# Strassen-like q/k projections of a transformer layer: seven block products combined with three additions instead of five, squares added by another engine

## The chip, the cores and the metric

The kernel runs on one core of a Trainium2 chip. The core has a matrix engine (TensorE, PE), three engines for elementwise work (VectorE or DVE, ScalarE or ACT, GpSimd or POOL) and a queue that issues transfers (SyncE, SP). Each engine works through its own instructions in order and waits for the others by semaphores. The metric is the device time of one launch in microseconds (us), median over the runs.

## The reference

One layer over x of 2 batches x 512 tokens x 512 columns, all in float32:

```python
q = hidden_states @ Wq + bq          # 512 -> 4096 = 32 heads x 128
k = hidden_states @ Wk + bk
v = hidden_states @ Wv + bv
q = rms_norm(q, gq); k = rms_norm(k, gk)      # over all 4096 columns
attn = softmax(q k^T / sqrt(128)) per head
x = layernorm(x + (attn @ v) @ Wo + bo)
gate, up = lora(x, gate_w, ...), lora(x, up_w, ...)     # 512 -> 1376, rank 16
x = layernorm(x + lora(silu(gate) * up, down_w, ...))   # 1376 -> 512
```

## The kernel before

**Precision.** Each float32 operand of a matmul is split into a high part (rounded to the matmul's format by a copy, mostly on ACT) and a low part (operand minus high part, mostly on DVE). One product is three matmuls: high x high, high x low, low x high.

**Stages.** (1) q and k are computed for all heads, transposed (head column by token), and stored to a scratch tensor in DRAM, while the sums of their squares are collected for the norm; (2) for each batch, attention over 32 heads (scores, softmax, transposes, values) and a merge, which multiplies the heads' outputs with Wo in eight steps of four heads; (3) the feed-forward part. In the merge each step needs two 512 KB slabs of Wo split on DVE (`split_wo(p, slabs)`): slab 0 into w_hi[0]/w_lo[0], slab 1 into qk_hi[0]/qk_lo[0]. A slab's buffer is free when PE has used the heads before (oT_used).

**The first stage** is the one that the change rewrites. A unit n is a pair of heads: units 0 to 15 for k, 16 to 31 for q. Its weight slab (512 x 256) is four blocks of 256 x 128, A11, A12 (head 0) and A21, A22 (head 1) in `ws_stage`; the tokens are four blocks of 256 x 512, B11, B21 (batch 0) and B12, B22 (batch 1). The four results C11, C21, C12, C22 (128 x 512 each) take seven block products instead of eight, from four sums of weight blocks (S1 to S4, `combine`, four DVE operations per unit) and four differences of token blocks (`x_sum`, once). A product P1 to P7 is six matmuls of 128 x 128 by 512. After a product comes its combination: some products go on accumulating in the PSUM bank of an earlier one, others are added by DVE, and what leaves PSUM through ACT gets the bias on the way.

Before, bank A holds P1 (evicted as C11's share), then P1 + P6, then + P7, then + P5; P3, P4 and P2 have banks of their own. DVE makes five additions per unit: u2_add (P1 + P6 + P3 into u_buf), c21_add (bank A + P4), u3_sub (takes bank A from u_buf), c11_add, c12_add. P7 waits for u2_add and P5 for u3_sub, because the next product goes into the bank that they read.

Each engine's order is written out by hand as `period(...)`, one call per unit, in loops of two units. The later products of unit n - 1 stand in period n. ACT makes the high parts of the weight blocks and sums (`high_a`, `high_a22` and two pairs of sums), four evictions, and the square of each result; POOL adds the squares into `acc` (`add_square`); DVE makes the low parts (`low_a`, `low_a22` and two pairs of sums); SP loads a slab two units ahead and stores four results. Unit 0 stands apart: its operands come straight after the loads, and all the differences of token blocks are made there on DVE, two of the low parts on POOL.

The sums over q for batch 1 (`sum_q(1)` on PE, then `rms_root(1)` on ACT, then `rq_scales(1)` on DVE) stand between the first two merge steps of batch 0. In the merge of batch 1, the LoRA factors `la`, `lb` of the feed-forward part are split (`split_lora`), folded into its weights (`fold_gu`) and x1, the layer's middle result, is transposed (`transpose_x1`, `x1T_high`, `x1T_low`).

## Time and profile before

| | us |
|---|---|
| median of 3 runs (lowest, highest) | 1422.52 (1419.12, 1423.66) |
| the profiled execution | 1419.37 |
| its span, first to last instruction | 1417.5 |
| PE busy | 1356.3 (96%) |
| DVE busy | 1125.1 (79%) |
| ACT busy | 844.1 (60%) |
| POOL busy | 554.3 (39%) |

Busy shares are means over stages with different limits; what bounds a stage is read from that stage. Matmuls overlap, so a matmul's duration (about 0.39 us) is longer than the distance to the next (about 0.23 us). Two operations that follow each other on DVE or ACT overlap by a little as well. Each row of the trace has its start, its duration, engine, source line, output <- inputs and shapes; in brackets the idle time of the engine before it, and what ended that.

### The profile page before, as it was taken

Reading aid. Unit: us, or ns where it says so; the run is one execution under the profiler, and the core shown is the slowest. Engines: PE = TensorE matmul, PEld = TensorE weight load, DVE = VectorE, ACT = ScalarE, POOL = GpSimd, SP = SyncE. Lnnn points to the kernel's source line nnn. Section 1 sums busy time; section 2 is a strip of 40 time slices with the busy share of each in tenths; the row PEclk is TensorE's granted clock in tenths of the full one; section 3 lists DMA queues with packets and bytes.
Section 4 is the critical chain, followed back from the end, with each engine's and each line's share of the span. In section 5 each row is a group of like instructions: output and inputs, shape, how many; then the busy total and the mean of one; then the engine's idle time right before and its main releaser. Section 6 shows DMA issues by size and latency. Waiting matters only on the chain.

```text
span 1417.5 us, 25123 instructions
## 1 busy us (share of the span) xinstructions
PE 1356.3 (96%) x7147; PEld 1144.5 (81%) x7147; DVE 1125.1 (79%) x2362; ACT 844.1 (60%) x1610; POOL 554.3 (39%) x637
## 2 busy tenths in 40 slices
PE   6999999999999999999989899999999989999998
PEld 5777777777788888888868688888888878888886
DVE  7999999999888888888767688888888867554324
ACT  5666666666777777777522477777777623232222
POOL 2455455554533233323356323332333366322212
PEclk8999999999999999999999999999999999999999
DMA  4444445444422232222324223222322252412002
GB/s 129 141 145 158 141 162 158 141 151 151 136 74 74 74 89 74 74 74 81 113 76 132 82 77 86 75 73 75 88 74 67 70 173 89 162 36 65 12 1 89
DMA packets 95012, 139.59 MB, mean 98 GB/s; under 512 B 8608, under 2 KB 47216, under 8 KB 94976
## 3 DMA queue, kind: packets, MB, share of 16 engines
q1 hardware_dynamic: 94336, 137.05, 30.8%
q0 software_dynamic: 640, 2.10, 0.4%
q8 instruction: 18, 0.29, 0.1%
q14 instruction: 18, 0.15, 0.0%
HBM read 101.37 MB, written 37.75 MB: 98 GB/s over the span
## 4 chain that ended last, share of the span: by engine, by line
PE 72%; DVE 17%; issue 7%; DMA 2%; ACT 1%; DVEq 1%; SPq 0%; POOL 0%; ACTq 0%
PE bank L1501 16%; PE bank L1503 15%; PE bank L1502 15%; PE bank L1666 8%; PE bank L1646 4%; PE bank L1642 4%; PE bank L1641 4%; DVE comb L1146 3%; DVE comb L1143 2%; PE bank L1543 2%; PE bank L1545 1%; PE bank L1544 1%; DVE c_out L1199 1%; DVE ws_lo L1152 1%; DVE u_buf L1184 1%
## 5 line engine op out<-in xcount | busy, mean ns | idle before, releaser
L846 ACT ACTIVATE slots<-slots,neg_max,rq 128x512 f32<-128x512 f32 x256 | 208.5, 815 | 107.2 <-POOL neg_max L593 104.9
L1323 DVE TENSOR_TENSOR pT_lo<-bank,pT_hi 128x512 fp32r<-128x512 f32 x256 | 176.3, 689 | 87.2 <-ACT pT_hi L852 87.2
L545 POOL TENSOR_TENSOR acc<-acc,slots 128x512 f32<-128x512 f32 x128 | 172.4, 1347 | 179.3 <-ACT slots L755 172.6
L1305 DVE CUSTOM_DVE_ANT_0 slots<-bank,rk_rows 128x512 f32<-128x512 f32 x256 | 175.4, 686 | 1.3 <-issue 1.3
L852 ACT ACTIVATE pT_hi<-bank 128x512 fp32r<-128x512 f32 x256 | 144.8, 591 | 50.2 <-PE bank L1666 48.5
L1543 PE MATMUL bank<-xc_hi,ws_hi 128*128 128x512 f32 x320 | 129.8, 406 | 30.9 <-DVE u_buf L1184 21.9
L555 POOL TENSOR_TENSOR qk_lo<-kbuf,qk_hi 128x512 fp32r<-128x512 f32 x64 | 82.6, 1290 | 170.0 <-ACT qk_hi L764 170.0
L1666 PE MATMUL bank<-ident,slots 128*128 128x128 f32 x1024 | 143.9, 273 | 2.9 <-DVE slots L1318 2.9
L593 POOL TENSOR_TENSOR neg_max<-row_max,neg_rq 128x1 f32<-128x1 f32 x256 | 52.2, 204 | 241.6 <-DVE row_max L1305 241.4
L1666 PEld LDWEIGHTS bank<-ident,slots 128*128 128x128 f32 x1024 | 121.7, 141 | 21.0 <-DVE slots L1318 3.8
L755 ACT ACTIVATE slots<-c_out 128x512 f32<-128x512 f32 x128 | 80.3, 628 | 81.9 <-DVE c_out L1191 42.2
L1642 PE MATMUL bank<-w_hi,xT_lo 128*128 128x256 f32 x512 | 127.3, 282 | 0.0
L1641 PE MATMUL bank<-w_hi,xT_hi 128*128 128x256 f32 x512 | 126.9, 281 | 0.0
L1545 PE MATMUL bank<-xc_hi,ws_lo 128*128 128x512 f32 x320 | 126.3, 395 | 0.0
L1544 PE MATMUL bank<-xc_lo,ws_hi 128*128 128x512 f32 x320 | 126.1, 394 | 0.0
L1501 PE MATMUL bank<-qk_hi 128*128 128x512 f32 x256 | 117.7, 460 | 3.9 <-DVE qk_lo L1265 3.7
L1318 DVE TENSOR_SCALAR slots<-slots,inv_sum 128x512 f32<-128x512 f32 x256 | 115.1, 492 | 3.5
L1543 PEld LDWEIGHTS bank<-xc_hi,ws_hi 128*128 128x128 f32 x320 | 60.8, 190 | 56.4 <-DVE c_out L1180 32.5
L1501 PE MATMUL bank<-pT_hi,w_hi 128*128 128x512 f32 x256 | 101.6, 397 | 2.6 <-DVE pT_lo L1323 2.5
L1503 PE MATMUL bank<-qk_hi,qk_lo 128*128 128x512 f32 x256 | 102.0, 398 | 0.0
L1642 PEld LDWEIGHTS bank<-w_hi,xT_lo 128*128 128x128 f32 x512 | 96.9, 189 | 5.2
L1641 PEld LDWEIGHTS bank<-w_hi,xT_hi 128*128 128x128 f32 x512 | 96.5, 188 | 5.6
(196 smaller groups left out, 3580.5 us busy)
## 6 DMA issues: line engine op xcount, KB each, us to landing
kq_scratch<-c_out SPq DMA_DIRECT2D x128, 256.0 KB, 2.0
w_stage<-wv SPq DMA_DIRECT2D x32, 512.0 KB, 3.8
kbuf<-kq_scratch SPq DMA_DIRECT2D x64, 256.0 KB, 2.9
qbuf<-kq_scratch SPq DMA_DIRECT2D x64, 256.0 KB, 2.7
w_stage<-wo SPq DMA_DIRECT2D x32, 512.0 KB, 3.4
ws_stage<-wk SPq DMA_DIRECT2D x16, 512.0 KB, 4.0
ws_stage<-wq SPq DMA_DIRECT2D x16, 512.0 KB, 4.0
gu_stage<-gate_w SPq DMA_DIRECT2D x5, 512.0 KB, 4.1
```

The source lines that it names most:

```text
L545: nc.gpsimd.tensor_tensor(total, total, slots[:, 4 + j, :], ALU.add).then_inc(added[j], 1)
L846: nc.scalar.activation(slots[:, s, :], slots[:, s, :], ACT.Exp, bias=neg_max[:, s:s + 1], scale=rq[:, TC * b + c:TC * b + c + 1], accum_ou ...
L852: nc.scalar.activation(pT_hi[:, j % 2, :], bank[2 + j % 2][:, :], ACT.Copy).then_inc(pT_hi_ready, 1)
L1305: nc.vector.tensor_tensor_reduce(out=slots[:, s, :], in0=bank[s_banks[c]][:, :], in1=rk_rows[b][:, :], scale=1.0, scalar=FLOAT_MIN, op0=AL ...
L1323: nc.vector.tensor_tensor(pT_lo[:, j % 2, :], bank[2 + j % 2][:, :], f(pT_hi[:, j % 2, :]), ALU.subtract).then_inc(pT_ready, 1)
L1501: nc.tensor.matmul(dst, a[0], b_[0], start=first, stop=False)
L1502: nc.tensor.matmul(dst, a[0], b_[1], start=False, stop=False)
L1503: return nc.tensor.matmul(dst, a[1], b_[0], start=False, stop=last)
L1543: nc.tensor.matmul(dst, a[0], hi[:, k, :], start=first and k == 0, stop=False, skip_group_check=True)
L1641: nc.tensor.matmul(dst, xT_hi[:, k, at:at + P], w_hi[0][:, k, :], start=k == 0, stop=False)
L1642: nc.tensor.matmul(dst, xT_lo[:, k, at:at + P], w_hi[0][:, k, :], start=False, stop=False)
L1666: last = nc.tensor.transpose(bank[2 + j % 2][:, c * P:(c + 1) * P], slots[:, TC * e + c, j * P:(j + 1) * P], ident[:, :])
```

## The change

- **Combination.** Bank A holds P1 (evicted to C11), then P1 + P6 (evicted to C21, u2_evict), then + P5, then + P3, which is C12 (c12_evict). Bank D holds P7 (evicted to C22, p7_evict), then + P4. DVE makes three additions: c21_add (bank D), c22_add (bank A after P5, before P3), c11_add (P2).
- **Order on PE** in period n: P1(n), P5(n-1), P7(n), P2(n), P3(n-1), P6(n), P4(n).
- **Squares.** DVE adds them to acc, in all units but for the last two additions of the last unit, which stay on POOL. POOL has no other work in the stage.
- **Unit 0** is computed by eight plain products, without sums or differences. Its loads come in smaller pieces and first; the differences of token blocks are needed from unit 1 on. All low parts of the tokens are on DVE.
- **SP**: the slab load stands behind two stores.
- **Merges.** Batch 0: rms_root(1) and rq_scales(1) go behind four more steps. Batch 1: la is split in three parts that stand between splits of Wo; fold_gu, the transposes of x1 and what hangs on them move one merge step back; three steps' loads of Wo are issued ahead of the loads of x1.

In order of the code (shortened):

```diff
@@ SP @@
+            sp.dma_start(ws_stage[0][:, 0:2, :], wk_v[:, 0:2, 0:W2]).then_inc(first_w_in, 16)
+            sp.dma_start(xraw[:, 1, 0, :], xT_v[:, 0, 0:S]).then_inc(first_x_in, 16)
+            sp.dma_start(xraw[:, 1, 1, :], xT_v[:, 1, 0:S]).then_inc(xb_in[1], 16)
+            sp.dma_start(ws_stage[0][:, 2:4, :], wk_v[:, 2:4, 0:W2]).then_inc(slab_in[0], 16)
             load_xb(0, 0, 1)
-            load_slab(0, wk_v, 0, 0)
-            load_xb(1, 0, 0)
             load_xb(2, 1, 0)
...
                 n = PAIRS * kind + p
+                if before is not None:
+                    store_c(JC21, n - 1, 1 - r, *before)
+                if before is not None:
+                    store_c(JC22, n - 1, 1 - r, *before)
                 if ahead is not None:
                     load_slab(n + 2, ahead[0], ahead[1], r)
...
-                load_wo(b, 2)
+                for p in range(2, 5):
+                    load_wo(b, p)
                 if b == NB - 1:
-                    sp.wait_ge(la_ready, 2)
+                    sp.wait_ge(la_ready, 6)
@@ POOL @@
-            period(0, 0, None, None)
-            period(0, 1, None, 0)
...
             k_low(0, 0)
@@ ACT @@
+            def evict(j, src, i, r, kind, p, done, out_, count):
+
+                act.wait_ge(done, count)
+                stored(j, i, r)
+                bias = b_kq[:, bass.ds(4 * p + 2 * (j % 2) + kind, 1)] if j < 2 else bias_of(kind, p, j % 2)
+                nc.scalar.activation(c_out[r][:, j, :], bank[src][:, :], ACT.Identity, bias=bias).then_inc(out_, 1)
...
+                    high_a(n + 1, *following)
+                if before is not None:
+                    square(JC21, n - 1, 1 - r)
+                p1_evict(n, i, r, kind, p)
                 if following is not None:
+                    high_s23(n + 1, following[1])
+                p7_evict(n, i, r, kind, p)
...
+                    square(JC22, n - 1, 1 - r)
+                    c12_evict(n - 1, i0, 1 - r, kind0, p0)
+                    square(JC12, n - 1, 1 - r)
                 if sums is not None:
                     rk_sqrt(sums)
+                u2_evict(n, i, r, kind, p)
                 square(JC11, n, r)
+                if following is not None:
+                    high_s14(following[1])
+                    high_a22(n + 1, following[1])
...
-                    rms_root(1)
                     act.wait_ge(oT_used, 4)
                     act.wait_ge(x_in, 16)
                     for i, k in enumerate(XT_ORDER):
                         oT_high_four(2 + i)
                         xT_high(k)
+                    rms_root(1)
@@ DVE @@
+            def c22_add(n, r):
+                dve.wait_ge(p5_done, n + 1)
+                dve.wait_ge(p7_out, n)
+                out_ = c_out[r][:, JC22, :]
+                nc.vector.tensor_tensor(out_, bank[A_BANK[r]][:, :], out_, ALU.add).then_inc(c22_ready, 1)
...
+                total = acc[:, 2 * kind + j // 2, :]
+                nc.vector.tensor_tensor(total, total, slots[:, 4 + j, :], ALU.add).then_inc(added[j], 1)
...
-                    rq_scales(1)
                     for i in range(KC):
                         split_wo(2 + i)
                         xT_low(i)
+                    rq_scales(1)
                     rk_inverse(1)
...
+                    def split_la(i):
+                        split_lora(la[:, i:i + 1, :], la_f[:, i:i + 1, :], 2, D, 2 * i, la_ready)
                     split_wo(2, (0,))
                     dve.wait_ge(la_in, 48)
-                    split_lora(la, la_f, 2, D, 0, la_ready)
+                    split_la(0)
                     split_wo(2, (1,))
+                    split_la(1)
+                    split_wo(3, (0,))
+                    split_la(2)
+                    split_wo(3, (1,))
                     dve.wait_ge(lb_in, 48)
                     split_lora(lb, lb_f, 1, W2, 0, lb_ready)
-                    split_wo(3, (0,))
+                    split_wo(4)
                     fold_gu(0, W2, FIRST_FOLD)
-                    split_wo(3, (1,))
+                    split_wo(5, (0,))
                     gu_low(0, 0, P)
                     gu_low(0, 1, P)
@@ PE @@
+            def plain(w_at, x, lows, dst, first, done=None):
+
+                hi, lo = x
+                for k in range(2):
+                    a = ws_hi[0][:, w_at + k, :], ws_lo[0][:, w_at + k, :]
+                    pe.wait_ge(xb_ready[lows[k]], 1)
+                    nc.tensor.matmul(dst, a[0], hi[:, k, :], start=first and k == 0, stop=False, skip_group_check=True)
+                    nc.tensor.matmul(dst, a[0], lo[:, k, :], start=False, stop=False, skip_group_check=True)
...
+            def p3(n, r):
+                pe.wait_ge(c22_ready, n + 1)
+                product(3, r, bank[A_BANK[r]][:, :], False)
...
+                product(1, r, bank[A_BANK[r]][:, :], True)
                 if before:
+                    p5(n - 1, 1 - r)
...
+                product(7, r, bank[D_BANK[r]][:, :], True)
...
+                    p3(n - 1, 1 - r)
...
+                pe.wait_ge(p1_out, n)
                 product(6, r, bank[A_BANK[r]][:, :], False)
...
+                pe.wait_ge(ws_a22, n + 1)
+                pe.wait_ge(p7_out, n)
+                product(4, r, bank[D_BANK[r]][:, :], False)
```

DVE, one period of the loop over k, before. `comb` holds the sums of weight blocks, `ws_lo` low parts, `c_out` results, `u_buf` the buffer of u2_add; in brackets the semaphores of the wait.

```order
L1174 TENSOR_TENSOR u_buf<-bank,u_buf 128x512 [waits p3_out,p6_done]
L1143 TENSOR_TENSOR comb<-ws_stage 128x256 [waits slab_in1]
...
L1148 TENSOR_TENSOR comb<-ws_stage,comb 128x256 [waits combined]
L1167 TENSOR_TENSOR ws_lo<-comb,ws_hi 128x512 [waits ws_hi_s13]
L1152 TENSOR_TENSOR ws_lo<-ws_stage,ws_hi 128x512 [waits ws_hi_a]
L1180 TENSOR_TENSOR c_out<-bank,c_out 128x512 [waits p4_out,p7_done]
L1184 TENSOR_TENSOR u_buf<-u_buf,bank 128x512 [waits u2_part]
L1157 TENSOR_TENSOR ws_lo<-ws_stage,ws_hi 128x256 [waits ws_hi_a]
L1162 TENSOR_TENSOR ws_lo<-comb,ws_hi 128x512 [waits ws_hi_s24]
L1191 TENSOR_TENSOR c_out<-bank,c_out 128x512 [waits p1_out,p2_done]
L1199 TENSOR_TENSOR c_out<-bank,u_buf 128x512 [waits squared2]
```

The same period on DVE in the changed kernel, with its own line numbers (L1159 is c21_add, L1165 c22_add, L1171 c11_add, L1181 the addition of a square to acc).

```order
L1159 TENSOR_TENSOR c_out<-bank,c_out 128x512 [waits u2_out,p4_done]
L1181 TENSOR_TENSOR acc<-acc,slots 128x512 [waits added1,squared0]
L1128 TENSOR_TENSOR comb<-ws_stage 128x256 [waits slab_in1]
...
L1133 TENSOR_TENSOR comb<-ws_stage,comb 128x256 [waits combined]
L1165 TENSOR_TENSOR c_out<-bank,c_out 128x512 [waits p7_out,p5_done]
L1137 TENSOR_TENSOR ws_lo<-ws_stage,ws_hi 128x512 [waits ws_hi_a]
L1142 TENSOR_TENSOR ws_lo<-ws_stage,ws_hi 128x256 [waits ws_hi_a]
L1152 TENSOR_TENSOR ws_lo<-comb,ws_hi 128x512 [waits ws_hi_s14]
L1181 TENSOR_TENSOR acc<-acc,slots 128x512 [waits added0,squared1]
L1171 TENSOR_TENSOR c_out<-bank,c_out 128x512 [waits p1_out,p2_done]
L1147 TENSOR_TENSOR ws_lo<-comb,ws_hi 128x512 [waits ws_hi_s23]
L1181 TENSOR_TENSOR acc<-acc,slots 128x512 [waits added2,squared3]
```

Two operations on u_buf are gone, and four additions to acc have come (the fourth, the square of C12, follows the last row).

Before, ACT at the same place, from the high parts of the token differences to the eviction of P1 of unit 0 (L735):

```order
L694 ACTIVATE xc_hi<-traw 128x1024 [waits t_ready] x4
L700 ACTIVATE ws_hi<-ws_stage 128x512 [waits slab_in1,bias_ready]
L713 ACTIVATE ws_hi<-comb 128x512
L703 ACTIVATE ws_hi<-ws_stage 128x256
L728 ACTIVATE u_buf<-bank,bk_c 128x512 [waits p3_done]
L707 ACTIVATE ws_hi<-comb 128x512 [waits combined]
L735 ACTIVATE c_out<-bank,b_kq 128x512 [waits p1_done]
```

ACT at the start of the changed kernel, from the biases to the eviction of P1 of unit 1 (the last row, L711 waiting for p1_done). L711 is `evict`, L729 `square`, L674 the high part of a block of tokens.

```order
L711 ACTIVATE c_out<-bank,b_kq 128x512 [waits p1_done,bias_ready]
L711 ACTIVATE c_out<-bank,b_kq 128x512 [waits p7_done]
L686 ACTIVATE ws_hi<-comb 128x512 [waits combined]
L674 ACTIVATE xc_hi<-traw 128x1024 [waits t_ready] x2
...
L711 ACTIVATE c_out<-bank,bk_c 128x512 [waits p5_done]
L711 ACTIVATE c_out<-bank,bk_c 128x512 [waits p3_done]
...
L695 ACTIVATE ws_hi<-comb 128x512
L692 ACTIVATE ws_hi<-ws_stage 128x256
...
L680 ACTIVATE ws_hi<-ws_stage 128x512 [waits p2_done,slab_in0]
L711 ACTIVATE c_out<-bank,b_kq 128x512 [waits p1_done]
```

Now unit 0's four evictions and squares and the token differences stand between each other, all ahead of unit 1's first eviction.

## Rows read from the trace of the kernel before

**Rows 1.** Busy times by stretch: us, busy per engine (instructions), granted PE clock, DMA share, GB/s.

```profile
31.40:348.00 316.60, 295.68 (x1266) 235.07 (x1265) 313.82 (x391) 204.01 (x359) 157.84 (x117) 1.00 0.45 147
375.00:710.00 335.00, 334.21 (x2059) 294.08 (x2058) 278.88 (x792) 251.02 (x507) 114.07 (x194) 1.00 0.27 82
1158.00:1161.00 3.00, 2.73 (x7) 2.15 (x8) 2.12 (x5) 0.00 (x0) 0.00 (x0) 0.50 0.84 285
```

**Rows 2.** Waits of PE: total us, times, longest.

```profile
PE bank L1543 <- DVE u_buf L1184: 21.9, 27, 1.1
```

**Rows 3.** The chain that ended last: start, us, what (27 such combinations).

```profile
51.50 1.17 DVE comb L1143
...
327.30 1.17 DVE comb L1143
...
374.08 0.87 PE bank L1666 x6
```

**Rows 4.** Timeline of PE: warm-up, one period without waits, sum over k, first scores.

```profile
3.36 6.29 PE L1599 MATMUL bank<-ident 128*128 128x128 f32 x36 [3.36 <-POOL ident L527]
...
35.32 0.39 PE L1543 MATMUL bank<-xT_hi,ws_hi 128*128 128x512 f32 x1
...
44.84 0.39 PE L1543 MATMUL bank<-xT_hi,ws_hi 128*128 128x512 f32 x1
...
202.25 1.02 PE L1564 MATMUL bank<-acc,ones 128*128 128x512 f32 x2
...
359.02 0.47 PE L1501 MATMUL bank<-qk_hi 128*128 128x512 f32 x1 [0.17 <-issue]
```

**Rows 5.** Timeline of DVE, 20 to 28.6 us.

```profile
20.10 4.62 DVE L1133 TENSOR_TENSOR xc_lo<-traw,xc_hi 128x1024 fp32r<-128x1024 f32 x4
...
24.91 0.42 DVE L1143 TENSOR_TENSOR comb<-ws_stage 128x256 f32<-128x256 f32 x1
...
26.38 0.69 DVE L1167 TENSOR_TENSOR ws_lo<-comb,ws_hi 128x512 fp32r<-128x512 f32 x1
...
27.58 0.42 DVE L1157 TENSOR_TENSOR ws_lo<-ws_stage,ws_hi 128x256 fp32r<-128x256 f32 x1
27.91 0.68 DVE L1162 TENSOR_TENSOR ws_lo<-comb,ws_hi 128x512 fp32r<-128x512 f32 x1
28.52 0.68 DVE L1191 TENSOR_TENSOR c_out<-bank,c_out 128x512 f32<-128x512 f32 x1
```

**Rows 6.** Groups of instructions from 60 to 340 us: busy us, mean ns, idle before.

```profile
L545 POOL TENSOR_TENSOR acc<-acc,slots 128x512 f32<-128x512 f32 x106 | 143.1, 1350 | 137.3 <-ACT slots L755 131.1 <-POOL acc L545 1.6
...
L755 ACT ACTIVATE slots<-c_out 128x512 f32<-128x512 f32 x107 | 67.2, 628 | 69.9 <-DVE c_out L1191 38.6 <-DVE c_out L1180 30.5
...
L1162 DVE TENSOR_TENSOR ws_lo<-comb,ws_hi 128x512 fp32r<-128x512 f32 x27 | 48.1, 1781 | 0.0
...
L748 ACT ACTIVATE c_out<-bank,b_kq 128x512 f32<-128x512 f32 x27 | 18.6, 689 | 2.9 <-DVE c_out L1199 1.8 <-issue 0.2
```

**Rows 7.** Timeline of ACT at the start.

```profile
4.92 1.06 ACT L694 ACTIVATE xT_hi<-xraw 128x1024 fp32r<-128x1024 f32 x1 [2.83 <-DMA xraw<-xT]
...
10.99 1.06 ACT L694 ACTIVATE xc_hi<-xraw 128x1024 fp32r<-128x1024 f32 x1 [0.85 <-DMA xraw<-xT]
```

**Rows 8.** Timeline of PE in the merges of batch 0 and batch 1.

```profile
720.92 0.80 PE L1501 MATMUL bank<-w_hi,pT_hi 128*128 128x512 f32 x1 [5.92 <-DVE w_lo L1032]
...
1158.27 0.79 PE L1501 MATMUL bank<-qk_hi,w_hi 128*128 128x512 f32 x1 [3.02 <-DVE qk_lo L1032]
...
1165.26 1.00 PE L1523 MATMUL bank<-lb,la 80*128 80x256 f32 x7
```

**Rows 9.** Timeline of DVE in the merges.

```profile
715.34 0.18 DVE L1293 RECIPROCAL rms<-rms 128x4 f32<-128x4 f32 x1 [7.91 <-ACT rms L837]
...
1149.38 0.95 DVE L1053 CAST la<-x_rows 80x1536 fp32r<-80x1536 f32 x1
...
1153.12 1.40 DVE L1027 CAST qk_hi<-w_stage 128x512 fp32r<-128x512 f32 x1
```

More of the change, by code:

```diff
@@ L128, in layer_kernel @@
             c_out = [sp_(f"c_out{i}", [P, 4, S]) for i in range(2)]
-            u_buf = [sp_(f"u_buf{i}", [P, S]) for i in range(2)]
+            sp_("unused", [P, 2, S])
             sp_("below_split", [P, 20, S])
@@ new lines, in _ @@
+            high_s23(1, 1)
+            for j, s in ((3, 3), (2, 1)):
+                act.wait_ge(t_ready, T_COUNT[s])
+                xb_high(xc_hi[:, 2 * j:2 * j + 2, :], traw[:, s, :, :])
+            square(JC11, 0, 0)
+            square(JC21, 0, 0)
+            evict(JC12, PLAIN_BANK[0], 0, 0, 0, 0, p5_done, c12_ready, 1)
+            evict(JC22, PLAIN_BANK[1], 0, 0, 0, 0, p3_done, c22_ready, 1)
+            for j, s in ((1, 2), (4, 0)):
+                act.wait_ge(t_ready, T_COUNT[s])
+                xb_high(xc_hi[:, 2 * j:2 * j + 2, :], traw[:, s, :, :])
@@ L815, in _ @@
+            high_s14(1)
+            high_a22(1, 1)
+            square(JC22, 0, 0)
+            square(JC12, 0, 0)
             half = PAIRS // 2
-            period(0, 0, 0, 0, None, (0, 1))
-            period(0, 1, 0, 1, (0, 0, 0), (1, 0))
+            period(0, 1, 0, 1, None, (1, 0))
             with act.Fori(1, half) as i:
@@ L867, in _ @@
                     rms_root(0)
+                    square(JC22, SETS - 1, 1)
+                    c12_evict(SETS - 1, PAIRS - 1, 1, 1, PAIRS - 1)
+                    square(JC12, SETS - 1, 1)
                 else:
@@ L949, in _ @@
                 else:
-                    oT_high_four(2)
-                    oT_high_four(3)
+                    for p in range(2, 5):
+                        oT_high_four(p)
                     gu_high(0, 0, P)
@@ L1214, in period @@
                 if before is not None:
-                    c21_add(n - 1, 1 - r)
-                    u3_sub(n - 1, 1 - r)
+                    c22_add(n - 1, 1 - r)
                 if following is not None:
-                    low_a22(n + 1, following[1])
-                    low_s24(n + 1, following[1])
+                    low_a(n + 1, following[1])
+                low_a22(n, r)
+                low_s14(n, r)
+                add_square(JC21, n - 1, 0 if before is None else before)
                 for work in second:
@@ L1275, in first_wv @@
                 w_high(0, 1)
-            period(1, PAIRS - 1, 1, PAIRS - 1, None, first=(lambda: rk_inverse(0),),
+            period(1, PAIRS - 1, 1, 1, None, first=(lambda: rk_inverse(0),),
                    second=(lambda: q_low(0, 0, 0),), third=(first_wv,))
-            u2_add(SETS - 1, 1)
+            c21_add(SETS - 1, 1)
+            add_square(JC11, SETS - 1, 1)
             w_low(0, 0, 0)
             w_low(0, 0, 1)
-            c21_add(SETS - 1, 1)
-            u3_sub(SETS - 1, 1)
+            add_square(JC21, SETS - 1, 1)
+            c22_add(SETS - 1, 1)
             q_low(1, 1, 1)
-            c12_add(SETS - 1, PAIRS - 1, 1)
             for b in range(NB):
@@ L1534, in _ @@
                 x_blocks[j] = xc_hi[:, 2 * i:2 * i + 2, :], xc_lo[:, 2 * i:2 * i + 2, :]
-            W_AT = {1: 0, 2: 2, 4: 4, 6: 6, 3: 8, 5: 10, 7: 12}
+            W_AT = {1: 0, 2: 2, 4: 4, 6: 6, 7: 8, 5: 10, 3: 12}
+            def plain(w_at, x, lows, dst, first, done=None):
[5 more added lines that the diff above has]
+                    nc.tensor.matmul(dst, a[0], lo[:, k, :], start=False, stop=False, skip_group_check=True)
+                    last = nc.tensor.matmul(dst, a[1], hi[:, k, :], start=False, stop=not first and k == 1,
+                                            skip_group_check=True)
+                    if done is not None and len(done) == 2 and k == 0:
+                        last.then_inc(done[1], 1)
+                if done is not None:
+                    last.then_inc(done[0], 1)
             def product(j, r, dst, first):
```

407 lines of the change are left out of this document (173 added, 234 removed).

## The prediction

> **What bounds the kernel now.** I read the busy times by stage first, then the waits of TensorE, then the lines of the projection stage, and last single stretches of the timelines. The stage that computes q and k, up to about 348 us, has VectorE (DVE) busy 313.8 of 316.6 us and TensorE (PE) 295.7 [rows 1]. In attention PE is busy 334.2 of 335.0 us, at the 2.4 GHz level (1.00) throughout [rows 1]: there nothing but fewer matmuls helps, and the change touches none. PE's largest wait is in the first stage: 27 times, 0.81 us on the mean, for u3_sub on DVE [rows 2]. So DVE sets the pace of that stage. One period (a unit of two heads) takes (327.30 - 51.50) / 26 = 10.61 us [rows 3], while 42 matmuls that wait for nothing take 44.84 - 35.32 = 9.52 us [rows 4].
>
> Why DVE needs 10.61 us is in two groups. Early, while GpSimd (POOL) does nothing, four combinations of weight blocks take 26.38 - 24.91 = 1.47 us, a 512-wide low part (27.58 - 26.38) / 2 = 0.60, the half-sized one 0.33 and the next low part 0.61 [rows 5]. By these, DVE's 14 operations of a period (five additions, three wide and one half low part, four combinations) would take 8 x 0.605 + 0.33 + 1.47 = 6.6 us. The other 4.0 us are stretch: the same low part of L1162 means 1.78 us in the loop against 0.68 early [rows 5, 6], and POOL has four square additions of 1.35 us in each period [rows 6]. An operation with both inputs in SBUF loses about a POOL addition's length when the two meet.
>
> **The steady period.** Removed from DVE: two additions, 1.2 us. Added: four square additions, which have the shape and memory of a low part, so 0.60 each, 2.4 us. Removed from POOL: everything in the stage, hence the 4.0 us of stretch. DVE's new sum is 10 x 0.605 + 0.33 + 1.47 = 7.85 us, below PE's 9.52. ScalarE (ACT) keeps four squares (0.63), four evictions (at most 0.69), three wide copies and a half one: under 7.8 us by durations [rows 6]. So PE should bound the period, if no wait lies in the way. I lay the period out from P1(n) at 0, each product 1.36 us, its result 0.17 us later:
> - P5(n-1) at 1.36 needs u2_evict(n-1), whose P6 ended at -1.2; eviction 0.7, so about -0.4.
> - P3(n-1) at 5.44 needs c22_add(n-1). DVE's chain: P4(n-1) over at 0.2, c21_add, a square, four combinations, c22_add: 0.2 + 0.6 + 0.6 + 1.5 + 0.6 = 2.9; c22_add itself must wait for P5(n-1), 2.9. Ready at 3.7, margin 1.7 us, the tightest.
> - P6(n) at 6.8 needs p1_evict(n), P4(n) at 8.16 needs p7_evict(n): ready near 2.4 and 5.0.
> - P1(n+1) at 9.52 needs c12_evict(n-1) (P3 over at 7.0, so 7.7); P5(n) at 10.9 needs u2_evict(n), queued on ACT behind that eviction and a square: 9.1.
> The slab load is moved past two stores on the SP queue and waits for low_a22(n), to near 4.7; a slab read at 10.4 leaves it 5.7 us, and another 1.7 of slack stands behind it on DVE. 512 KB pieces came 1.5 us apart with the queue full [rows 7]. So the loop should run at 9.52 us.
>
> **The start.** Loads: the first 512 KB were there at 4.92, the fifth at 10.99 [rows 7], 1.5 us each; the new order brings the same bytes, the slab for unit 1 near 12.5. PE's warm-up ends at 3.36 + 6.29 = 9.65 [rows 4] either way. Unit 0 now needs no combinations: 48 plain matmuls, 10.9 us, whose last low part follows the fifth load: 10.99 + 1.06 (ACT) + 1.15 (DVE, 4.62 / 4 [rows 5]) = 13.2, needed at 17.8. Then P1, P2 and P7 of unit 1 (4.1) to 24.6. There I see a new wait: P6(1) needs p1_evict(1), the last of 17 ACT operations that start after the biases. DVE: 13.2 + 1.15 + 1.47 + 0.6 + 0.3 = 16.7. ACT: five evictions, four 1024-wide copies, four squares, three and a half copies, 12.5 us by durations [rows 6, 7], 0.07 less each back to back (on DVE 0.68 long, 0.61 apart [rows 5]): 28.0 to 29.2, I take 28.3. PE idles 3.7 us, and after the 3.02 us wait of [rows 8] the clock was at 1.2 GHz (0.50 [rows 1]): 24 matmuls took 6.99 us where 24 x 0.227 = 5.44, 1.55 lost. P1(2) starts at 28.3 + 2.7 + 1.55 = 32.6, where before it was 44.84.
>
> Then 29 periods (276.1), the two sums over k (1.0 each at most [rows 4], unchanged in number), six more products of unit 31 and the step to the first scores: 32.6 + 276.1 + 2.0 + 9.5 + 0.3 = 320.5, against 359.02 [rows 4]. **38.5 us less.** Of the head of attention: 15.1 us from there to the first transposes now [rows 3, 4]. After it the same two products, four scores and values remain; the sum over q now waits on DVE for c21_add(31) and a square's addition behind the casts and two low parts of Wv (four operations of 0.6), and c12_evict(31) and a square (0.7 and 0.6) come before the exponentials on ACT, while on DVE two additions are gone. I take no change, with 1.5 us to either side.
>
> **The merges.** Batch 0: PE stood 5.92 us [rows 8] because ACT's rms_root(1) waited for PE's sum over q, and DVE waited 7.91 us for it [rows 9] ahead of the next split of Wo. With both moved behind four steps, that split starts when its buffer is free, 24 matmuls (5.4 us) and the sum over q ahead of its use, and itself takes 3 to 4 us. Gone: 5.92 and the 1.2 GHz stretch after it, taken as 1.55. The three moved scale operations (0.2 each [rows 9]) stand before a later split of Wo and may cost 0.5 there: **7.0 us**. Batch 1: PE stood 3.02 us for a split that DVE began 3.74 us late, the LoRA rounding of 1149.38 to 1153.12 [rows 9]. Two thirds of it now come behind: 2.5 less, and a wait of 0.5 us should not lower the clock (1.55 more). Behind it gu_low and x1T_low now stand before half a split of Wo: I expect about 1.3 us of new wait there. From 0 to 4.6, I take **2.5 us**. More loads of Wo also go ahead of the x1 loads; these have a whole merge step.
>
> Sum: 38.5 + 7.0 + 2.5 = 48.0. The profiled execution took 1419.4 us (span 1417.5): 1371.4. The median of the runs is 3.1 us above it; I carry half and predict 1373.
>
> **A rule weighed.** DVE is idle for nothing in this stage [rows 1, 6]. The Trainium skill, Perfetto Trace Analysis, "Optimizing Scalar/DVE Operations": a saturated DVE may shed work to Scalar or even GPSIMD, but these two share an SBUF read port, so that moves between them might not help. The first half speaks against taking the squares back. By the first half alone the change would end at the 1438 us of the first rival below, by the second at the 1373 above. The rows side with the second: early, with POOL idle, there is no stretch [rows 5].
>
> **Rivals.**
> - **Slower**: DVE stays the bound. Mechanism: the 1.78 us are no meeting with POOL but the loop's own (ACT and the DMAs write the same SBUF then), so DVE keeps its 4.0 us and gets the squares: 10.61 - 1.2 + 2.4 = 11.8 us. Thirty periods: 32.6 + 354 = 386.6 at scores, +27.6, less 9.5 of merges: 1438. It decides from a period of (359.0 + 9.5 - 32.6) / 30 = 11.2 us. For it: DVE truly is full. Against: 1.78 - 0.68 is 1.10, nearly one POOL addition of 1.35, and the early stretch had loads and ACT copies beside it too. 4 in 100.
> - One turn of eviction shows on PE in each period, as 0.81 us do now [rows 2]: P6 or P5 waits for ACT, whose queue holds a square or c12_evict waiting ahead. 30 x 0.8 = 24: 1397. Against: margins of 1.7 us or more. 12 in 100.
> - The merges move their waits on instead of losing them (later splits of Wo are late, for DVE has the same work): 1373 + 7 = 1380. 10 in 100.
> - The change gives nothing beyond the new start because slabs or stores come late and hold ACT: about the time before. 2 in 100.
>
> **Numbers.** The forecast has 72 in 100, itself between 1366 (no clock loss, 4.6 us in batch 1, a quick head) and 1381. The range to 1392 takes in the moved waits and the smaller half of the exposed turns. What lies within 0.3% (4.3 us) of the time before cannot be told from no change. Faster 0.94, same 0.02, slower 0.04.
>
> **What would show it.** Right: PE without waits from about 36 to 320 us, P1 to P1 in 9.52 us, DVE busy below 90% there, its low parts at 0.68, POOL empty until the k low parts; one PE wait of 3 to 4 us near 25 us with a half-speed stretch behind it; no wait after the sum over q in the merge of batch 0. Wrong: DVE operations with two SBUF inputs above 0.7 us with POOL idle; repeated PE waits for ACT in the loop; first scores later than 330 us; or the clock at 0.50 somewhere in the dense stage.

## The result, and the profile after

The changed kernel takes 1378.78 us (median of 4 runs, 1378.25 to 1379.84) against 1422.9 us: a ratio of 0.9696, 95% interval 0.9678 to 0.9714. The forecast was 1373, range 1366 to 1392. The profiled execution took 1378.25 us, span 1375.8, so 41.7 us less than the span before; 48.0 less had been forecast.

First the chain of waits of both kernels (start, us, what). The first transposes (x6) are the mark where attention has started, the first x8 of batch 1 the end of batch 0's merge; 1102.70 and 1063.38 are the last of batch 1's even heads, 1259.31 and 1217.57 a feed-forward step that is the same in both. Before:

```profile
818.04 0.87 PE bank L1666 x8
...
1102.70 0.87 PE bank L1666 x8
...
1259.31 0.96 PE bank L1523 x8
```

After:

```profile
327.16 1.45 PE bank L1582 x8
...
341.21 0.87 PE bank L1686 x6
...
778.49 0.87 PE bank L1686 x8
...
1063.38 0.87 PE bank L1686 x8
...
1217.57 0.96 PE bank L1521 x8
```

With the rows of PE's timeline after (start, duration, what; in brackets its idle time and what ended that), which answer to [rows 4]:

```profile
3.38 5.87 PE L1623 MATMUL bank<-ident 128*128 128x128 f32 x36 [3.38 <-POOL ident L541]
9.00 0.49 PE L1541 MATMUL bank<-xT_hi,ws_hi 128*128 128x512 f32 x1
...
28.35 0.77 PE L1556 MATMUL bank<-xc_hi,ws_hi 128*128 128x512 f32 x1 [4.08 <-ACT c_out L711]
...
33.61 0.59 PE L1556 MATMUL bank<-xT_hi,ws_hi 128*128 128x512 f32 x1
...
182.09 1.02 PE L1576 MATMUL bank<-acc,ones 128*128 128x512 f32 x2
...
306.73 1.02 PE L1576 MATMUL bank<-acc,ones 128*128 128x512 f32 x2
...
321.25 0.39 PE L1499 MATMUL bank<-qk_hi 128*128 128x512 f32 x1
...
327.16 1.45 PE L1582 MATMUL bank<-ones,acc 128*128 128x1 f32 x8 [3.03 <-DVE acc L1181]
```

the 41.7 us fall apart so:

| stretch | before | after | difference | forecast |
|---|---|---|---|---|
| to the first product of unit 2 | 44.84 | 33.61 | -11.2 | -12.2 |
| from there to the first scores | 314.18 | 287.64 | -26.5 | -26.3 |
| first scores to first transposes | 15.06 | 19.96 | +4.9 | 0 (1.5 to either side) |
| to the first x8 of batch 1 (merge of batch 0 in it) | 443.96 | 437.28 | -6.7 | -7.0 |
| batch 1, merge of batch 1 | 441.27 | 439.08 | -2.2 | -2.5 |
| rest | 158.19 | 158.23 | 0 | 0 |

The two sums over k stand 13 units apart: 202.25 [rows 4] to 339.79 before, 137.5 us, and 124.6 after. With one pair of sums (0.9) off, that is 10.51 and 9.52 us a period; the latter is PE's 42 matmuls and nothing else. Busy times by stretch (us, busy of PE, PEld, DVE, ACT, POOL with counts, granted clock, DMA share, GB/s), to set beside [rows 1]:

```profile
34.00:318.00 284.00, 284.00 (x1250) 234.34 (x1249) 238.32 (x442) 200.58 (x356) 0.75 (x1) 1.00 0.49 166
31.40:348.00 316.60, 312.52 (x1390) 258.48 (x1389) 262.05 (x499) 220.25 (x393) 11.26 (x14) 0.99 0.48 163
```

DVE is busy 238.3 of 284.0 us, 84%, 7.99 us a period (7.85 forecast), and POOL has one operation between 34 and 318 us. The groups of instructions from 60 to 300 us show no stretch; the 512-wide low part that stood at 1.78 us in [rows 6] is now L1147:

```profile
L1181 DVE TENSOR_TENSOR acc<-acc,slots 128x512 f32<-128x512 f32 x101 | 69.3, 686 | 25.0 <-ACT slots L729 25.0
L1147 DVE TENSOR_TENSOR ws_lo<-comb,ws_hi 128x512 fp32r<-128x512 f32 x25 | 17.0, 681 | 0.0
```

The largest of PE's waits that are left (total us, times, longest):

```profile
PE bank L1556 <- ACT c_out L711: 4.1, 1, 4.1
PE bank L1499 <- DVE qk_lo L1255: 3.7, 2, 2.4
...
PE bank L1582 <- DVE acc L1181: 3.0, 1, 3.0
```

The 27 waits for u3_sub are gone and none took their place. From the warm-up to the first transposes two waits of over 3 us are left: one at 28.35 us, which was forecast, and one at 327.16, which was not. DVE's rows at the second:

```profile
323.46 0.68 DVE L1181 TENSOR_TENSOR acc<-acc,slots 128x512 f32<-128x512 f32 x1
324.06 1.28 DVE L1017 TENSOR_TENSOR w_lo<-w_stage,w_hi 128x512 fp32r<-128x512 f32 x2
325.26 1.75 DVE L1181 TENSOR_TENSOR acc<-acc,slots 128x512 f32<-128x512 f32 x1
```

The addition of 325.26 is what the sum over q waits for. Two low parts of Wv stand ahead of it, and it takes 1.75 us while POOL makes a low part of k beside it (324.80 to 326.46).

In the merges the wait of 5.92 us [rows 8] is gone, and others have come. In batch 1 PE waited twice before, 3.02 us [rows 8] and

```profile
1149.51 0.50 PE L1501 MATMUL bank<-w_hi,pT_hi 128*128 128x512 f32 x1 [0.72 <-DVE w_lo L1032]
```

and after it waits once in the merge of batch 0 and four times in that of batch 1 (the two not shown take 0.47 and 0.41 us):

```profile
727.26 0.49 PE L1499 MATMUL bank<-w_hi,pT_hi 128*128 128x512 f32 x1 [1.47 <-DVE w_lo L1017]
...
1109.74 0.50 PE L1499 MATMUL bank<-w_hi,pT_hi 128*128 128x512 f32 x1 [0.96 <-DVE w_lo L1017]
...
1152.72 0.50 PE L1499 MATMUL bank<-qk_hi,w_hi 128*128 128x512 f32 x1 [1.25 <-DVE qk_lo L1017]
```

### The profile page after: what moved, and what is told of

Same layout as the page of the kernel before. It is cut to its first block, busy times and chain, and to the rows that moved or that the text cites. A ratio compares the mean times of both kernels' runs of the same rounds, so it can differ in the third digit from the quotient of the medians.

```text
span 1375.8 us, 24752 instructions
## 1 busy us (share of the span) xinstructions
PE 1345.2 (98%) x7153; PEld 1146.1 (83%) x7153; DVE 1048.7 (76%) x2423; ACT 843.0 (61%) x1610; POOL 379.8 (28%) x509
## 4 chain that ended last, share of the span: by engine, by line
PE 89%; DVE 5%; DMA 2%; ACT 2%; issue 2%; SPq 1%; POOL 0%; DVEq 0%; ACTq 0%; POOLq 0%
PE bank L1499 16%; PE bank L1501 15%; PE bank L1500 15%; PE bank L1686 8%; PE bank L1556 7%; PE bank L1558 7%; PE bank L1557 7%; PE bank L1666 4%; PE bank L1662 4%; PE bank L1661 4%; DMA w_stage<-wo 1%; DMA xraw<-xT 1%; DVE qk_lo L1017 0%; DVE w_hi L1012 0%; DMA w_stage<-wv 0%
## 5 line engine op out<-in xcount | busy, mean ns | idle before, releaser
L1556 PE MATMUL bank<-xc_hi,ws_hi 128*128 128x512 f32 x310 | 123.0, 397 | 4.1 <-ACT c_out L711 4.1
L1557 PE MATMUL bank<-xc_lo,ws_hi 128*128 128x512 f32 x310 | 122.1, 394 | 0.0
L1558 PE MATMUL bank<-xc_hi,ws_lo 128*128 128x512 f32 x310 | 122.1, 394 | 0.0
L1181 DVE TENSOR_TENSOR acc<-acc,slots 128x512 f32<-128x512 f32 x126 | 88.6, 703 | 29.8 <-ACT slots L729 29.6
L1500 PE MATMUL bank<-qk_lo,qk_hi 128*128 128x512 f32 x256 | 101.2, 395 | 0.0
L1501 PE MATMUL bank<-pT_hi,w_lo 128*128 128x512 f32 x256 | 100.6, 393 | 0.0
```

The costliest lines, as they stand in the source:

```text
L1500: nc.tensor.matmul(dst, a[0], b_[1], start=False, stop=False)
L1501: return nc.tensor.matmul(dst, a[1], b_[0], start=False, stop=last)
L1556: nc.tensor.matmul(dst, a[0], hi[:, k, :], start=first and k == 0, stop=False, skip_group_check=True)
L1557: nc.tensor.matmul(dst, a[0], lo[:, k, :], start=False, stop=False, skip_group_check=True)
L1558: last = nc.tensor.matmul(dst, a[1], hi[:, k, :], start=False, stop=k == 1, skip_group_check=True)
```

## Experiments: the loop

**Five additions, squares on DVE.** The kernel before with only the square additions moved (units 0 to 28):

```diff
 def period(...):                      # DVE, kernel before
     u2_add(n - 1, 1 - r); combine(n + 1, *following)
+    add_square(JC11, n - 1, ...)
     low_s13(n, r)
+    add_square(JC22, n - 2, ...); add_square(JC12, n - 2, ...)
...
     c11_add(n, r)
+    add_square(JC21, n - 1, ...)
```

> The kernel before with one thing of the change alone: the square additions of units 0 to 28 run on DVE, POOL adds none in the loop; the five additions and the order of products stay. Theory (the 4.0 us of stretch per period are DVE operations that meet a POOL addition): the 512-wide low parts fall from 1.78 us to 0.68, DVE's sum is 6.6 + 2.4 = 9.0 us, just under PE's 9.52, so the period falls from 10.61 to between 9.6 and 9.9 and the time to 1393 to 1402 us. Rival 1 (the stretch is the loop's own, from ACT and the transfers): DVE keeps 4.0 us of stretch and gets 2.4 us more, period 13.0, time near 1495. Rival 2 (no stretch, but the five additions still stand in PE's way turn by turn): low parts at 0.68 and a period of 10.3 or more, time 1413 or more.

Measured: 1397.35 us, ratio 0.9842 (0.9827 to 0.9857). The sums over k stand 127.8 us apart, so a period is (127.8 - 0.9) / 13 = 9.76 us. Its groups of instructions:

```profile
L1201 DVE TENSOR_TENSOR acc<-acc,slots 128x512 f32<-128x512 f32 x99 | 68.0, 686 | 2.5
...
L1154 DVE TENSOR_TENSOR ws_lo<-comb,ws_hi 128x512 fp32r<-128x512 f32 x24 | 16.5, 687 | 0.0
```

DVE got 2.4 us more work per period and became faster, for every low part is back at 0.69 us. The loop's own writes are all still there, so the stretch came from POOL; the slower rival is out. Its DVE is busy 225.1 of 240.0 us, 9.15 us in a period of 9.76; 9.0 had been expected.

**Squares back on POOL.** The changed kernel with units 0 to 29 added by POOL:

```diff
+pool: with pool.Fori(1, PAIRS) as n:       # and likewise for q
+          for j in (JC11, JC21, JC22, JC12): add_square(j, n, 0)
 dve:  def period(...):
-          add_square(JC11, ...) ... add_square(JC12, ...)
```

> The changed kernel with the square additions of units 0 to 29 on POOL again, everything else as changed. Theory (meeting a POOL addition stretches a DVE operation by about its length): four meetings a period come back, some DVE operations with two SBUF inputs are near 1.78 us again, DVE's sum is 7.85 - 2.4 + 4.0 = 9.4 us, at PE's 9.52: the period is 9.5 to 9.8 and the time 1379 to 1388 us. Rival 1 (the stretch needs the old order of operations and does not come back): the operations stay at 0.68, the time stays at 1378 to 1380. Rival 2 (three additions instead of five are what matters and the squares cost more where they delay ACT's slots): waits of PE for ACT or DVE in each period, 0.8 us or more, time 1400 or more.

Measured: 1380.89 us, ratio 0.9725 (0.9710 to 0.9740), which is not told apart from the changed kernel's; the sums over k stand 124.6 us apart, a period of 9.52. The stretch is back, in four operations per period:

```profile
L551 POOL TENSOR_TENSOR acc<-acc,slots 128x512 f32<-128x512 f32 x100 | 136.0, 1370 | 102.7 <-ACT slots L741 102.7
...
L1159 DVE TENSOR_TENSOR ws_lo<-comb,ws_hi 128x512 fp32r<-128x512 f32 x25 | 29.6, 1186 | 0.0
L1140 DVE TENSOR_TENSOR comb<-ws_stage 128x256 f32<-128x256 f32 x25 | 27.2, 1088 | 0.0
L1143 DVE TENSOR_TENSOR comb<-comb,ws_stage 128x256 f32<-128x256 f32 x25 | 23.4, 938 | 0.0
L1145 DVE TENSOR_TENSOR comb<-ws_stage,comb 128x256 f32<-128x256 f32 x25 | 23.2, 930 | 0.9
...
L1164 DVE TENSOR_TENSOR ws_lo<-comb,ws_hi 128x512 fp32r<-128x512 f32 x26 | 17.7, 682 | 0.0
...
L1177 DVE TENSOR_TENSOR c_out<-bank,c_out 128x512 f32<-128x512 f32 x25 | 17.0, 681 | 0.0
```

Against 0.68 and 0.42 us alone these four lose 0.51 + 0.67 + 0.52 + 0.51 = 2.2 us a period, not the 4.0 expected: what meets what depends on the order. The additions with an operand in PSUM (c_out<-bank) lose nothing. And DVE, with 7.6 us a period, still fits under PE's 9.52. So of the two halves of the change either one alone takes the loop to PE's floor or near it: 9.76 by the move of the squares, 9.52 by the new combination. Together they win no more than the better. They do not leave DVE more room either: 1.5 us a period with the squares on DVE, 1.9 with the squares back on POOL. The new combination is three additions and a new order of operations at once; no run parts these two.

## Experiments: the merges

**Merges undone.** The changed kernel with the old order of both merges:

```diff
 ACT, batch 0:
+    rms_root(1)
     for i, k in enumerate(XT_ORDER): oT_high_four(2 + i); xT_high(k)
-    rms_root(1)
 DVE: rq_scales(1) likewise; batch 1: split_lora whole, fold_gu after split_wo(3, (0,)), and so on as before
```

> The changed kernel with the old order of both merges (root and scales of batch 1 ahead of the steps of batch 0's merge; the whole LoRA rounding ahead of the second split, fold before merge step 3). Theory (the merges' gain is the order alone): PE's wait of 5.9 us with its half-speed stretch comes back in batch 0, 6.6 us in all, and 3.0 us in batch 1, 2.4 in all: 1378.8 + 9.0 = 1388 us, 1386 to 1389. Rival (part of the gain comes from the earlier arrival or from what happens in stage 1, and not from the order): 4 us or less, under 1383.

Measured: 1385.65 us (1382.04 to 1389.75), ratio 0.9757 (0.9737 to 0.9777), 6.9 us above the changed kernel's median and just under the 1386 to 1389 expected. Its head of attention happened to be 2.4 us shorter than in the changed kernel's trace (17.6 us; why, below), so the merges are read from the chain: from the first transposes to the end 1044.2 us against 1034.6, 9.6 more, of which 6.2 up to the start of batch 1 and 3.4 behind it. PE's row in batch 0, then its only wait in the merge of batch 1, and DVE's row behind that wait:

```profile
686.25 0.79 PE L1491 MATMUL bank<-w_hi,pT_hi 128*128 128x512 f32 x1 [5.92 <-DVE w_lo L1017]
```

```profile
PE bank L1491 <- DVE w_lo L1017: 4.7, 1, 4.7
```

```profile
1113.40 1.83 DVE L1012 CAST w_hi<-w_stage 128x512 fp32r<-128x512 f32 x2 [7.32 <-DMA w_stage<-wo]
```

The wait of 5.92 us is that of [rows 8] to the hundredth: in batch 0 the order is what it costs. Batch 1 is another matter. The wait of 3.02 us behind the LoRA rounding did not come back; PE stood ahead of the rounding, for a split whose load of Wo landed 12.2 us after its issue, against 10.3 in the changed kernel. Two further kernels with the new order (the square before the low parts, and both reorderings) have that wait too, 2.69 and 2.93 us, with loads of 11.7 and 11.8 us. So the part of batch 1 is not shown by this run.

**A load of Wo first** (with the reordered head below): in batch 1 a slab of Wo and the LoRA rows are issued ahead of x, bias and gate/up.

```diff
+    load la_f, lb; load_wo(b, 2, (0,))
     load res, bo
-    load la_f, lb
     load_gu(0, W2)
-    load_wo(b, 2)
+    load_wo(b, 2, (1,))
```

> The reordered head of attention, and in the merge of batch 1 one slab of Wo and the LoRA rows ahead of the loads of x, bias and gate/up on the SP queue. Theory (in batch 1 DVE's chain begins with a load of Wo that lands 10 us after its issue behind 2.7 MB of other loads, and PE then waits 1.0 + 1.3 + 0.8 us for it split by split): the slab lands 4 us earlier, the first two of these waits go, 2 to 3 us less than the reordered head alone: 1371.5 to 1373 us. Rival (DVE's own work between 1107 and 1152 us is the bound there, however early it starts, or the delayed loads arrive late in turn): within 1 us of 1374.6.

Measured: 1373.98 us, ratio 0.9668 (0.9655 to 0.9682), 0.7 us under the reordered head alone and not told apart from it. The wait of 0.9 us for w_lo went; that of 1.3 us for the split behind it stayed as it was. That is the rival's number. That DVE's own work sets the stretch is the reading that is left; it was not varied by itself.

## Experiments: the start

From unit 0's first matmul to unit 2's first the changed kernel takes 33.61 - 9.00 = 24.6 us. (Starts are counted from unit 0's first matmul, which came at 9.0 to 10.3 us in these kernels.) Four more kernels have the same code there, and their traces show how much one trace says (us):

| trace | to unit 2 | to unit 3 | PE's wait before P6 | from P6 to unit 2 |
|---|---|---|---|---|
| the changed kernel | 24.6 | 34.4 | 4.08 | 5.26 |
| merges undone | 24.9 | 34.7 | 4.37 | 5.26 |
| a load of Wo first | 24.9 | 34.6 | 4.41 | 5.26 |
| the square before the low parts | 23.2 | 32.8 | 3.60 | 4.40 |
| head reordered | 22.9 | 32.4 | 3.23 | 4.41 |

Twelve matmuls 0.227 us apart take 2.72 us, so the lower clock behind the wait cost 2.5 us in three of these traces and 1.7 in two. A start that differs by less than about 2 us from the changed kernel's shows no gain by one trace.

**One eviction earlier.**

```diff
+p1_evict(1, ...)                      # ACT
 evict(JC12, PLAIN_BANK[0], ...)
 evict(JC22, PLAIN_BANK[1], ...)
...
-p1_evict(1, ...)
```

> The changed kernel with one line moved: ACT's eviction of unit 1's first product stands ahead of unit 0's last two evictions and everything behind them. Theory (the wait near 25 us has DVE behind it, and ACT is only the last to arrive): product P6 starts without a wait, and the next product, P4, waits 4 to 5 us for its low part, which DVE makes near 30 us; the lower clock comes behind that, and from unit 0's first matmul to unit 2's first takes 23.5 to 24.6 us (24.6 in the changed kernel). Rival (the place of this one eviction on ACT is the cause): the later wait is under 1.5 us, the stretch takes 20 to 21 us.

Measured: 1378.43 us (one run), 34.31 - 9.77 = 24.54 us to unit 2. P6 went through without a wait, and P4 stood instead:

```profile
31.61 0.77 PE L1558 MATMUL bank<-xc_hi,ws_hi 128*128 128x512 f32 x1 [5.19 <-ACT c_out L711]
```

The row names ACT again, but the eviction it names waits in ACT's order behind an operation that waits for DVE:

```profile
30.26 0.63 ACT L686 ACTIVATE ws_hi<-comb 128x512 fp32r<-128x512 f32 x1 [1.17 <-DVE comb L1135]
```

The wait moved one product on and grew.

**Start reordered.** ACT and DVE take first what units 1 and 2 need next, and unit 0's squares last.

```diff
 DVE: xb_low(7, ...)
+     low_a22(1, 1); low_a(2, 0); low_s14(1, 1)
      xb_low(8, ...)
+     combine(2, 1, 0); low_s23(2, 0); c11_add(1, 1)
+     for j in (JC11, JC21, JC22, JC12): add_square(j, 0, 0)
 ACT: p1_evict(1), high_a22(1), p7_evict(1), high_a(2) moved up likewise
```

> The changed kernel with another order on ACT and DVE from 17 to 35 us: ACT evicts the first product of unit 1 as soon as it is over, makes the high parts and token differences that unit 1 and 2 need next, and leaves unit 0's squares to the end; DVE makes the low parts of unit 1's last blocks and of unit 2's first before it combines unit 2, and adds unit 0's squares last. Theory (the 4.08 us wait is only that first eviction standing at the end of ACT's queue, and the 2.5 us behind it the lower clock): wait and lower clock go, at most 1.5 us of new waits come, 5 to 6 us less: 1373 to 1374 us. Rival (DVE bounds the start: it has no gap between 12.7 and 26.6 us): the waits come back one or two products later, long enough to lower the clock again, and 0 to 2 us are won: 1377 to 1379.

Measured: 1379.02 us, ratio 0.9708 (0.9692 to 0.9725): nothing. The old wait is gone, and one of 3.50 us stands before P3(1), with the lower clock behind it (the next matmuls take 0.63 us):

```profile
38.19 0.69 PE L1571 MATMUL bank<-xc_hi,ws_hi 128*128 128x512 f32 x1 [3.50 <-DVE c_out L1173]
38.68 0.63 PE L1572 MATMUL bank<-xc_lo,ws_hi 128*128 128x512 f32 x1
```

The first product of unit 3 starts 44.02 - 9.42 = 34.6 us after unit 0, in the changed kernel 43.36 - 9.00 = 34.4.

**Second reordering.** c21, c11 and c22 of unit 1 and the low parts of units 2 and 3 come ahead of the combination of unit 3:

```diff
      combine(2, 1, 0); low_s23(2, 0)
+     c21_add(1, 1); c11_add(1, 1); c22_add(1, 1)
      for j in (JC11, JC21, JC22, JC12): add_square(j, 0, 0)
+     low_a22(2, 0); low_s14(2, 0); low_a(3, 1); combine(3, 1, 1)
```

> The reordered start with DVE's c21, c11 and c22 additions of unit 1 and the low parts of units 2 and 3 ahead of the combination of unit 3, unit 0's squares between. Theory (the first reordering lost its gain to one wait of 3.5 us, the c22 addition of unit 1 behind four squares and a combination on DVE, with the lower clock behind it): no wait above 1.2 us before 45 us, no stretch at 0.50, the first product of unit 3 starts near 38.5 us instead of 43.4 (44.0 in the first reordering): 1373 to 1375 us. Rival (DVE has too much to do before 45 us in any order): a wait of 2 us or more remains somewhere before 60 us and less than 2 us is won.

Measured: 1378.18 us, ratio 0.9693 (0.9679 to 0.9708). No matmul of the start ran at the lower clock, but PE still waited:

```profile
38.06 0.50 PE L1584 MATMUL bank<-xc_hi,ws_hi 128*128 128x512 f32 x1 [1.18 <-ACT c_out L711]
...
41.42 0.47 PE L1584 MATMUL bank<-xc_hi,ws_hi 128*128 128x512 f32 x1 [1.71 <-ACT c_out L711]
```

Unit 3 starts 42.89 - 10.31 = 32.6 us after unit 0, 1.8 us sooner than in the changed kernel's trace, but no sooner than in the best traces of the table; unit 0 itself began 1.3 us later in this kernel. The expected 5 us are not there, nor a gain in the time. "Less than 2 us" was the rival's number, though its wait of 2 us or more is not there either (1.71 at most).

**Fewer squares at the start.** The same with unit 0's four additions cut to one column:

```diff
-add_square(j, 0, 0)
+add_square(j, 0, 0, 1)               # width 1 instead of 512
```

> The second reordered start with unit 0's four square additions cut to their first column: the sums of squares leave out unit 0 but for that column, and DVE has 4 x 0.5 = 2.0 us less to do there. Theory (any order of the start is bound by DVE's work until it has caught up): PE's two waits of 1.2 and 1.7 us shrink by about 2 us together, and from unit 0's first matmul to unit 3's first takes 30.5 to 31.2 us instead of 32.6. Rival (ACT, which the waits name, is the bound): 32.2 to 32.7 us.

Measured: 1374.19 us (one run). Unit 3 starts 41.79 - 10.24 = 31.55 us after unit 0: 1.0 of the 2.0 us taken from DVE, and the two waits, still named for ACT, fell to 0.6 and 1.2 us. That lies between the two expectations. The second reordering and "both" below have 32.6 us each, so the 1.0 us stands out from them: by this one trace DVE's work is a part of the bound at the start; what the rest is stays open. (Of the 4.0 us in time, 2.8 are a head of attention of 17.3 us against 20.1, which this edit does not touch.)

## Experiments: the head of attention

**The square before the low parts.**

```diff
 c21_add(SETS - 1, 1); add_square(JC11, SETS - 1, 1)
-w_low(0, 0, 0); w_low(0, 0, 1)
 add_square(JC21, SETS - 1, 1); c22_add(SETS - 1, 1)
+w_low(0, 0, 0); w_low(0, 0, 1)
```

> The changed kernel with two lines of DVE's tail in another order: the last addition into the sum over q of batch 0 (and the last c22 addition) ahead of the two low parts of Wv instead of behind them. Theory (the head of attention is longer than before because these two low parts, 1.28 us, stand between the square and its addition, and PE has the sum over q as its next step): the addition starts near 324.2 us instead of 325.3, PE's wait for it falls from 2.0 to 3.0 us to 1 to 1.9, less or nothing of the stretch at 0.50 follows, and first scores to first transposes takes 16 to 17 us instead of 20.0 (17.6 in the three other kernels with the same head); time 1375 to 1377.5. Rival (ACT sets the head: the last eviction and square, the table load and the exponentials follow the product P3 anyway): the wait at the sum goes but stands again before the first transposes, 17.6 or more, time as the changed kernel.

Measured: 1375.59 us, ratio 0.9674 (0.9659 to 0.9689). First scores to first transposes: 337.03 - 320.46 = 16.6 us, as expected; the wait at the sum fell to 0.95 us.

```profile
324.29 1.02 PE L1582 MATMUL bank<-ones,acc 128*128 128x1 f32 x8 [0.95 <-DVE acc L1181]
```

**Head reordered.**

```diff
 PE:  p5(SETS - 1, 1)
-     sum_q(0)
      for c in range(2, TC): scores(h0, 0, c, FIRST_S[b])
      p3(SETS - 1, 1)
+     sum_q(0)
 DVE: c22_add, add_square(JC21) ahead of the two w_low
```

> The changed kernel with its head of attention in another order: PE takes the other two score blocks and the product P3 before the sum over q, and DVE adds c22 and the last square ahead of the two low parts of Wv. Theory (it is the place of the sum on PE against that of the addition on DVE): PE has 18 matmuls (4.1 us) to do while the addition comes, waits 0 to 0.5 us there, keeps 1.00, and first scores to first transposes is 14.5 to 15.5 us, as in the kernel before (15.1): 1373.5 to 1375. Rival (ACT sets the head): 17 us or more, at most 1 us less than when only the addition is moved.

Measured: 1374.64 us (1373.54 to 1377.48), ratio 0.9678 (0.9663 to 0.9693); its slowest run is below the changed kernel's fastest, though the intervals of the ratios overlap. First scores to first transposes 334.44 - 319.77 = 14.67 us. The sum waits for nothing:

```profile
325.21 0.95 PE L1582 MATMUL bank<-ones,acc 128*128 128x1 f32 x8
...
334.44 0.87 PE L1686 MATMUL bank<-ident,slots 128*128 128x128 f32 x6 [0.55 <-DVE slots L1308]
```

and the clock stays at 1.00 up to the first transposes, where the changed kernel ran at 0.50 (busy times by stretch, first this kernel, then the changed one):

```profile
325.00:334.00 9.00, 7.46 (x60) 6.98 (x58) 7.30 (x24) 7.67 (x16) 3.41 (x7) 1.00 0.62 203
```

```profile
328.50:333.60 5.10, 5.10 (x13) 4.04 (x14) 2.81 (x14) 0.78 (x2) 1.98 (x5) 0.50 0.13 49
```

The rival, by which ACT keeps the head at 17 us or more, is out: 5.3 us went between these two traces, of which 2.4 are within what the changed head does by itself (17.6 us in the trace of merges undone, see the end). The order on PE alone was not run. Behind its first transposes this trace fell to the lower clock all the same:

```profile
336.00:338.00 2.00, 2.00 (x7) 1.51 (x6) 1.74 (x6) 0.89 (x2) 0.70 (x2) 0.50 0.33 122
```

and the step from these transposes to the next ones of the chain took 11.73 us instead of 10.18, so 1.55 us went back there. The two other kernels with this head kept 1.00 at that place.

**Both reorderings together.**

> Both reorderings, of the start and of the head of attention, in the changed kernel. Theory (they are stretches apart, each on the path that sets the end): the gains add up, 4.8 and 4 to 5 us: 1368 to 1371 us. Rival (an earlier start of attention meets its transfers: slabs of Wv or the k and q loads come late): one of the two gains is missing, 1373 to 1376.

Measured: 1374.10 us, ratio 0.9665 (0.9651 to 0.9678). The head is there in full (14.67 us), the start adds nothing that the time shows: unit 0 began at 9.94 us, and the wait for w_lo in the merge of batch 1 was 2.9 us instead of 0.9 that time. The gains did not add up. By the table there was little to add: with the old start the trace of the reordered head reached unit 3 after 32.4 us, this one after 32.6.

## Why the prediction was right, and where not

- **What bounds.** Right. DVE's stretch was POOL's, as moving the squares alone showed (1.78 to 0.69 us), and without it PE bounds the loop. Two counts are off and change nothing: DVE's operations of a period are 13, not 14 (the sum has 13), and the 10.61 us come from DVE's marks; by PE's marks the period was 10.51.
- **The steady period.** Right to the hundredth: 9.52 us, 26.5 us won where 26.3 stood in the sum. No turn of eviction became visible, so the 1397 rival is out. What the sum did not say is that the two halves are not added: each reaches the floor, or comes within 0.24 us of it, alone. The count of stretch (4.0 us) holds for the old order only; in the new one the same four POOL additions cost DVE 2.2 us.
- **The start.** The wait came where the sum has it, and P6 started at 28.35 us where it says 28.3. The size is off by 1.0 us, all of it behind P6: the mis-sized term is the lower clock, 1.55 us in the sum and 2.5 in this trace, where 12 matmuls stood 0.43 us apart instead of 0.227. In two traces of the same code it was 1.7, so part of the miss is this trace. The cause that the sum gives, ACT's queue alone, failed: moved up, the eviction won nothing. The sum follows DVE only up to the biases (16.7 us; 17.5 measured) and leaves out the differences of token blocks and their low parts behind them; in the trace DVE is busy 20.06 of the 20.8 us from 12.7 to 33.5.
- **The head of attention.** This step failed: "I take no change, with 1.5 us to either side", measured +4.9. The text lists what stands ahead of the addition on DVE, the two low parts of Wv among it, but not that the change also moves the sum over q forward on PE: before, it stood behind both products, four scores and the first values, now directly behind P5. Work between a wait and its cause is cover, and the change took it away. The wait is 3.03 us, and the twelve matmuls behind it at 0.50 (1.2 GHz) lose about 0.2 us each. The size of the miss is partly chance: in four of the seven kernels with this head it took 17.3 to 17.6 us, in three 18.7 to 20.1; before, it took 15.06.
- **The merges.** The sizes are right: 6.7 for 7.0 and 2.4 for 2.5 in the trace (the merge of batch 1 alone: 156.6 to 154.2). Batch 0 is right in its mechanism too: undone, it cost 6.2, with the same wait; the three scale operations moved behind took 1.24 us in front of a later split, a cast of that split 1.78 us instead of 0.69 with the merges undone, and PE waited 1.47 us for it, where 0.5 had been put. In batch 1 the waits for the most part moved on, as the rival has it: 3.74 us in two before, 3.09 in four after. What was won there is mostly the lower clock behind the 3.02 us, 1.55 by the prediction's own count. The 1380 of that rival is near the time measured, but by the head and not by the merges.
- **Slower and same.** Both out by the period.
- **The rule weighed.** The trace goes with the second half of the rule in the Trainium skill, Perfetto Trace Analysis, "Optimizing Scalar/DVE Operations", that moving work between DVE and GpSimd might not help: at the same five additions a period took 10.51 us with POOL adding the squares and 9.76 without. In the new order it neither helped nor hurt the period, 9.52 us both ways.

Misses: -48.0 forecast, -41.7 measured; 4.9 of the 6.3 us are the head, 1.0 the start, 0.4 the loop, the merges and the rest.

## What to carry to other kernels

Before an operation that waits is moved forward on one engine, count the work that stood between it and its cause on both engines; what looks like a free place in the order may have been its cover. Where two edits attack the same bound, work out the floor that each reaches alone: their gains are not added when the first already hands the bound to another engine. And a wait is named for the engine that arrives last; if moving that one operation only moves the wait, the bound is in what the engine itself waits for. And before a stretch of one trace is called won, look at the same stretch in other kernels that have the same code there: here the start differed by up to 2.3 us and the head of attention by up to 2.8 us between kernels with no edit at that place.
